# An adaLN attention and expert block: square roots on ScalarE, later bulk loads, an earlier key copy and three more idle products

### What does this kernel compute?

```python
mod = (silu(c) @ wmod).reshape(4, 6, 1, 128)
sa, ca, ga, sb, cb, gb = (mod[:, i] for i in range(6))   # ga, gb: size at least 0.25
h = layernorm(x) * (1 + ca) + sa                  # over 128 features
q, k, v = heads(h @ Wq.T), heads(h @ Wk.T), heads(h @ Wv.T)
scores = q @ k.T / sqrt(8) - slope[h] * abs(i - j)        # causal
x = x + ga * (merge(softmax(scores) @ v) @ Wo.T)
h = layernorm(x) * (1 + cb) + sb
e = argmax(h @ gate_w.T)                          # one of 8 experts per token
x = x + gb * (h + h @ expert_w[e].T)
```

### What was edited?

It has four parts. The first and the last layernorm take the square root of variance plus epsilon on ScalarE; VectorE then takes a reciprocal and one correction step of three instructions, where it had a bit trick and two correction steps. For this ScalarE loads the table of the square root near the start, that of the exponential again at place (1, 0), and that of the square root again near the end; clearing `v_aug` moves from ScalarE to GpSimd, and the load of `c` from SyncE's queue to ScalarE's. The bias and mask rows of the second stack and the inputs of batches 2 and 3, 1 MB in all, are issued behind the first maxima rows, at places (2, 2) and (3, 1). The keys of batch 1 are copied by ScalarE at place (3, 2), right after their product, and the input of batch 1 for its projections at (1, 2), instead of at (4, 0) and (2, 0). The idle products at the start are 13 instead of 10.

```diff
@@ -60,7 +60,7 @@
     RUNS = [(0, 3), (3, 2), (5, 1)]
 
 
-    (FILL_START, FILL_NORM, FILL_AFTER, FILL_PLACE, FILL_TASK, FILL_BOTH) = 10, 2, {"norm1": 1, "key": 7}, 2, 1, 1
+    (FILL_START, FILL_NORM, FILL_AFTER, FILL_PLACE, FILL_TASK, FILL_BOTH) = 13, 2, {"norm1": 1, "key": 7}, 2, 1, 1
     LAG = 4
     AB, BB = 3, 2
     PW = 1280
...
...
@@ -382,7 +388,6 @@
         @block.sync
         def _(sp):
             sp.dma_start(x_sb[:, 0, :, :], x[0].rearrange("(t p) d -> p t d", p=128)).then_inc(loaded_x, 16)
-            sp.dma_start(c_sb[:, :], cT).then_inc(loaded_c, 16)
             sp.dma_start(wmod_sb[:, 0:2 * D], wmod[:, 0:2 * D]).then_inc(loaded_mod, 16)
             sp.dma_start(ident_sb[:, :], ident).then_inc(loaded_ident, 16)
             sp.dma_start(wq_sb[:, :], wqT).then_inc(loaded_wq, 16)
@@ -435,9 +440,6 @@
             fetch_early()
             for dst, src in ((wo_sb[:, :], woT), (gw_sb[:, :], gwT), (order_sb[:, :], order), (ew_in[:, :, :], ewT)):
                 sp.dma_start(dst, src).then_inc(loaded_w, 16)
-            rows(1)
-            sp.dma_start(x_sb[:, 2:B, :, :], x[2:B].rearrange("b (t p) d -> p b t d", p=128))\
-                .then_inc(loaded_x_rest, 16)
 
             for g, k in PLACES:
                 if 0 <= g // 8 + 1 < B and g >= 0:
@@ -469,6 +471,11 @@
                             at = R_HALF * (c % 2) + R_MAX
                             dst = q_stack[n // QUADS % 2][at:at + 2, pair * T:(pair + 1) * T]
                             sp.dma_start(dst, maxT[2 * c:2 * c + 2, n % 2, :]).then_inc(max_rows[n % 2], 16)
+                if (g, k) == (2, 2):
+                    rows(1)
+                if (g, k) == (3, 1):
+                    sp.dma_start(x_sb[:, 2:B, :, :], x[2:B].rearrange("b (t p) d -> p b t d", p=128))\
+                        .then_inc(loaded_x_rest, 16)
                 if batch_at(STORED, g, k, -3, B - 2) is not None:
                     n = g // 8 - 3
 
@@ -519,6 +526,9 @@
                 nc.gpsimd.tensor_tensor(part[2], rest[:, s, :], part[1], ALU.subtract).then_inc(parts_done[s], 1)
 
             nc.gpsimd.memset(idle_sb[:, :].bitcast(f32), 0.0).then_inc(idle_cleared, 1)
+            nc.gpsimd.memset(eps_sb[:, :], EPS).then_inc(eps_ready, 1)
+            for i in range(2):
+                nc.gpsimd.memset(v_aug[:, i, :, :, :], 0.0).then_inc(v_cleared, 1)
             pool.wait_ge(v_cleared, 2)
             nc.gpsimd.memset(v_aug[:, :, :, :, DH:DH + 1], 1.0).then_inc(v_cleared, 1)
             newton_steps(1)
@@ -976,6 +986,11 @@
                 if half:
                     last.then_inc(norm_done, 1)
 
+            def std(n):
+
+                act.wait_ge(variances, n)
+                nc.scalar.activation(deviation[:, :], meanvar[:, :, 1], ACT.Sqrt, bias=eps_sb[:, :]).then_inc(deviations, 1)
+
             def exps(g, k):
                 u = g // 2
                 for par in range(2):
@@ -988,14 +1003,12 @@
                                          bank_of_b(n)[:, 0:WIDTH[k]], ACT.Exp).then_inc(b_emptied, 1)
 
 
-            act.wait_ge(idle_cleared, 1)
-            for i in range(2):
-                if i == 1:
-                    act.wait_ge(loaded_c, 16)
-                    nc.scalar.activation(c_exp[:, :], c_sb[:, :], ACT.Exp, scale=-1.0).then_inc(silu_exp, 1)
-                nc.scalar.activation(v_aug[:, i, :, :, :].rearrange("p t h w -> p (t h w)").rearrange("p (r c) -> p r c", c=256),
-                                     idle_sb[:, :].bitcast(f32).unsqueeze(1).broadcast_to([128, 8, 256]), ACT.Copy)\
-                    .then_inc(v_cleared, 1)
+            act.dma_start(c_sb[:, :], cT).then_inc(loaded_c, 16)
+            act.wait_ge(loaded_c, 16)
+            nc.scalar.activation(c_exp[:, :], c_sb[:, :], ACT.Exp, scale=-1.0).then_inc(silu_exp, 1)
+            act.wait_ge(eps_ready, 1)
+            nc.scalar.activation(table_probe[:, :], eps_sb[:, :], ACT.Sqrt)
+            std(1)
             act.wait_ge(mod_summed, 1)
             nc.scalar.activation(mod_sb[:, 0, :], e_bank[:, 0:B], ACT.Copy).then_inc(mod_ready, 1)
             nc.scalar.activation(mod_sb[:, 1, :], e_bank[:, B:2 * B], ACT.Identity, bias=1.0).then_inc(mod_ready, 1)
@@ -1009,6 +1022,7 @@
                                                  PLACE_BANKS[2 * k + s][at:at + R_HEAD, :], ACT.Copy)\
                                 .then_inc(placed_by_act, 1)
                 if (g, k) == (1, 0):
+                    nc.scalar.activation(table_probe[:, :], eps_sb[:, :], ACT.Exp)
                     act.wait_ge(mod_rest_summed, 1)
                     nc.scalar.activation(mod_sb[:, 2:4, :], b_bank[1][:, 2 * B:4 * B].rearrange("p (j b) -> p j b", j=2), ACT.Copy)
                     nc.scalar.activation(mod_sb[:, 4, :], b_bank[1][:, 4 * B:5 * B], ACT.Identity, bias=1.0)
@@ -1049,14 +1063,14 @@
                     nc.scalar.activation(onehotT[:, :], e_bank[0:E, 0:256].bitcast(bf16), ACT.Copy)\
                         .then_inc(onehot_copied, 1)
                 for name, n in tasks(g, k):
-                    if name not in LATER or n == 0:
+                    if name not in LATER or n < 2:
                         task(name, n)
                 if g < 0:
                     for s in range(2):
                         act.wait_ge(first_rest, s + 1)
                         nc.scalar.activation(parts[:, s, 1, :], rest[:, s, :], ACT.Copy).then_inc(first_split, 1)
                 for name, place in LATER.items():
-                    if batch_at(place, g, k, 1) is not None:
+                    if batch_at(place, g, k, 1, B, 2) is not None:
                         task(name, g // 8 + 1)
                 for places, name, ahead, last in ((N1_END, "norm1", 1, B), (N2_END, "norm2", -1, B - 1)):
                     for half, place in enumerate(places):
@@ -1068,6 +1082,8 @@
                 mine = slice(256 * half, 256 * half + 256)
                 act.wait_ge(last_attn_turned, half + 1)
                 nc.scalar.activation(attnT[:, mine], ATTN_BANKS[half][:, 0:256], ACT.Copy).then_inc(last_attnT, 1)
+            nc.scalar.activation(table_probe[:, :], eps_sb[:, :], ACT.Sqrt)
+            std(2)
             for half in range(2):
                 mine = slice(256 * half, 256 * half + 256)
                 act.wait_ge(last_normed_turned, half + 1)
@@ -1099,39 +1115,33 @@
                 for t in range(TT):
                     last = nc.vector.bn_aggr(meanvar[:, t, :], stats[:, t, :])
                 link(last)
+                if n in (0, len(NORMS) - 1):
+                    edge_root(n)
+                    return
+                link(nc.vector.tensor_scalar(var_eps[:, :], meanvar[:, :, 1], EPS, None, ALU.add))
+                link(nc.vector.tensor_scalar(half_bits[:, :], var_eps[:, :].bitcast(i32), 1, None,
+                                             ALU.logical_shift_right))
+                nc.vector.tensor_scalar(rstd[:, :].bitcast(i32), half_bits[:, :], -1.0, float(0x5F3759DF),
+                                        ALU.mult, ALU.add).then_inc(rsqrt_begun, 1)
+
+            def edge_root(n):
+
+                dve.sem_inc(variances, 1)
                 made = [nc.vector.tensor_scalar(var_eps[:, :], meanvar[:, :, 1], EPS, None, ALU.add)]
                 if n == 0:
 
                     dve.wait_ge(silu_exp, 1)
                     made.append(nc.vector.tensor_scalar(c_exp[:, :], c_exp[:, :], 1.0, None, ALU.add))
                 link(*made)
-                made = [nc.vector.tensor_scalar(half_bits[:, :], var_eps[:, :].bitcast(i32), 1, None,
-                                                ALU.logical_shift_right)]
                 if n == 0:
-                    made.append(nc.vector.reciprocal(c_exp[:, :], c_exp[:, :]))
-                link(*made)
-                last = nc.vector.tensor_scalar(rstd[:, :].bitcast(i32), half_bits[:, :], -1.0, float(0x5F3759DF),
-                                               ALU.mult, ALU.add)
-                if 0 < n < len(NORMS) - 1:
-                    last.then_inc(rsqrt_begun, 1)
-                    return
-                if n == 0:
+                    link(nc.vector.reciprocal(c_exp[:, :], c_exp[:, :]))
                     nc.vector.tensor_tensor(c_silu[:, :], c_exp[:, :], c_sb[:, :], ALU.mult).then_inc(silu_done, 1)
-
-                link(last)
+                dve.wait_ge(deviations, 2 if n else 1)
+                link(nc.vector.reciprocal(rstd[:, :], deviation[:, :]))
                 link(nc.vector.scalar_tensor_tensor(out=newton[:, :], in0=rstd[:, :], scalar=-0.5, in1=rstd[:, :],
                                                     op0=ALU.mult, op1=ALU.mult))
                 link(nc.vector.tensor_tensor(newton[:, :], newton[:, :], var_eps[:, :], ALU.mult))
                 link(nc.vector.scalar_tensor_tensor(out=rstd[:, :], in0=newton[:, :], scalar=1.5, in1=rstd[:, :],
-                                                    op0=ALU.add, op1=ALU.mult))
-
-                root = 0.375 ** 0.5
```

(12 more changed lines are left out.)

### What does the profiler show before the change?

The page is one execution under the profiler, slowest core; times in us unless marked ns, Lnnn a source line. Parts: engine busy times, 40 slices in busy tenths (PEclk is TensorE's granted clock), DMA queues, the critical chain, the costliest instruction groups (busy, mean ns, idle before and its releaser), DMA issues.

```text
span 226.4 us, 6519 instructions
## 1 busy us (share of the span) xinstructions
PE 193.2 (85%) x2239; PEld 122.1 (54%) x2239; DVE 168.3 (74%) x741; ACT 142.4 (63%) x303; POOL 112.7 (50%) x201
## 2 busy tenths in 40 slices
PE   7879996859788888688789999998889999879992
PEld 2535442425444355346345767764466766459892
DVE  3777977867977878999779679799887874003785
ACT  8357326656688686697886565887755679862100
POOL 0221052955595987256238955442676462479000
PEclk9799999985999999999999999999999999999999
DMA  5967994754000338600503467006000000510011
GB/s 133 181 239 248 248 147 149 145 173 109 3 1 4 117 91 219 140 2 4 187 6 143 98 195 130 3 6 232 6 2 5 2 4 3 176 61 3 9 39 46
DMA packets 16944, 21.00 MB, mean 93 GB/s; under 512 B 1912, under 2 KB 13968, under 8 KB 16400
## 3 DMA queue, kind: packets, MB, share of 16 engines
q1 hardware_dynamic: 14512, 18.23, 29.5%
q10 hardware_dynamic: 2400, 2.36, 5.0%
HBM read 13.08 MB, written 7.36 MB: 90 GB/s over the span
## 4 chain that ended last, share of the span: by engine, by line
PE 51%; ACT 21%; DVE 11%; issue 8%; DMA 6%; SPq 3%; ACTq 0%; DVEq 0%
ACT probs L987 14%; PE v_bank L765 12%; PE b_bank L726 9%; PE e_bank L608 8%; PE side L590 5%; PE a_bank L716 4%; DMA q_stack<-maxT 3%; DVE scored L1205 3%; DMA parts_scratch<-parts 2%; PE side L646 2%; SPq L471 2%; DVE picked L1317 2%; PE side L667 1%; PE side L649 1%; DVE stats L1091 1%
## 5 line engine op out<-in xcount | busy, mean ns | idle before, releaser
L1205 DVE CUSTOM_DVE_ANT_0 scored<-a_bank,causal_sb 128x512 bf16<-128x512 f32 (+3 forms) x256 | 111.3, 486 | 26.4 <-PE a_bank L716 25.6
L987 ACT ACTIVATE probs<-b_bank 128x512 f32<-128x512 f32 x178 | 84.4, 523 | 37.8 <-PE b_bank L726 32.6
L726 PE MATMUL b_bank<-q_stack,k_stack 63*128 63x128 bf16 (+2 forms) x414 | 55.4, 246 | 18.7 <-ACT probs L987 10.6
L545 POOL TENSOR_SCALAR_AFFINE_SELECT probs<-probs 128x512 f32<-128x512 f32 x64 | 39.0, 634 | 44.3 <-ACT probs L987 44.3
L716 PE MATMUL a_bank<-k_stack,q_stack 54*128 54x512 bf16 (+3 forms) x256 | 58.5, 308 | 1.4 <-ACT k_stack L1008 0.8
L726 PEld LDWEIGHTS b_bank<-q_stack,k_stack 63*128 63x128 bf16 (+1 forms) x414 | 25.1, 95 | 45.2 <-ACT probs L987 30.8
L765 PE MATMUL v_bank<-probs,v_aug 128*32 128x128 f32 (+2 forms) x896 | 45.0, 328 | 0.5 <-ACT probs L987 0.5
L765 PEld LDWEIGHTS v_bank<-probs,v_aug 128*32 128x32 f32 x896 | 23.4, 111 | 17.1 <-issue 10.8
L608 PE MATMUL e_bank<-ew_gated,masked 128*128 128x128 f32 x192 | 25.0, 280 | 0.0
L608 PEld LDWEIGHTS e_bank<-ew_gated,masked 128*128 128x128 f32 x192 | 22.7, 192 | 1.4 <-issue 0.8
L567 POOL TENSOR_TENSOR masked<-h2T,chosen 128x512 f32<-128x512 f32 x20 | 23.2, 1184 | 0.0
(11 more groups left out here) (177 smaller groups left out, 252.1 us busy)
## 6 DMA issues: line engine op xcount, KB each, us to landing
parts_scratch<-parts SPq DMA_DIRECT2D x8, 384.0 KB, 3.1
chosen<-onehot_scratch SPq DMA_DIRECT2D x3, 1024.0 KB, 4.8
parts_scratch<-parts SPq DMA_DIRECT2D x8, 256.0 KB, 3.1
q_stack<-parts_scratch ACTq DMA_DIRECT2D x3, 384.0 KB, 5.1
q_stack<-parts_scratch SPq DMA_DIRECT2D x3, 384.0 KB, 4.9
k_stack<-parts_scratch SPq DMA_DIRECT2D x3, 384.0 KB, 5.0
k_stack<-parts_scratch ACTq DMA_DIRECT2D x3, 384.0 KB, 5.7
parts_scratch<-parts SPq DMA_DIRECT2D x8, 128.0 KB, 3.1
```

The lines of the kernel that those rows point to most:

```text
L545: nc.gpsimd.affine_select(out=diag, in_=diag, compare_op=ALU.is_ge, fill=0.0, base=0, pattern=[[0, TT], [1, 128]], channel_multiplier=-1)\
L726: return nc.tensor.matmul(bank_of_b(6 * g + 2 * k + h)[:, at:at + cols], k_stack[b % 2][lo:hi, k0:k0 + 128], q_stack[b % 2][lo:hi, q0:q0 + ...
L987: nc.scalar.activation(probs[:, u % 2, 2 * (g % 2) + par, P_AT[k]:P_AT[k] + WIDTH[k]], bank_of_b(n)[:, 0:WIDTH[k]], ACT.Exp).then_inc(b_em ...
L1205: last = nc.vector.tensor_tensor_reduce(out=scored[:, n % 4, at:at + keys], in0=a_bank[n % AB][:, at:at + keys], in1=causal_sb[:, T - keys:T],
```

### How fast was the old version?

| What | Value |
|---|---|
| Time, median of 3 | 226.67 us (226.21 to 226.99) |
| The profiled execution: time, span | 228.16 us, 226.4 us |
| Busy: PE, DVE, ACT, POOL | 85%, 74%, 63%, 50% |
| Granted TensorE clock, 8.70 to 10.20 and 10.20 to 12.00 us | 0.50 and 0.58 |
| Granted TensorE clock, 49 to 52 us | 0.55 |
| First maxima rows: from the last issue (29.50 us) to landing | 5.85 us |
| Keys of batch 1: from the last store issue (43.63 us) to landing | 5.00 us |

### What was expected?

The prediction took latencies, not throughput, to bound the kernel near the change; 0.6 + 1.6 + 0.15 = 2.35 us, taken as 2.2 for imperfect carrying, gave 226.67 - 2.2 = 224.5 us, range 222.8 to 226.4.

### What happened to the run time?

The kernel now needs 1.0% less time.

The changed kernel took 225.19 us (median of 20 runs, 223.8 to 227.33), the kernel before on the same chip 228.06 us (20 runs, 225.84 to 230.98). The ratio is 0.9896, with a 95% interval of 0.9871 to 0.9922; on 226.67 us this is 2.36 us less, or 224.3 us. The profiled execution took 225.54 us, with a span of 223.8 us.

A forecast was written before the change was run, and what follows sets the result against it.

The forecast's parts named there:

- the opening: Start of the kernel, up to the projections: shorter root and no TensorE gap before the projections, counted as 0.6 us.
- two waits in the middle: TensorE's 1.23 us for the first maxima rows and ScalarE's 2.47 us for batch 1's stored keys: 1.6 us together.
- the end: Closing chain: experts hold TensorE to 212.75 us, transposes start at 212.90, so the shorter root brings only 0.15 us.
- a return for the late modulation products: Opening: three more idle products delay modulation to about 6.5 us but close TensorE's gap before 3.4 us of half-clock projections.
- The root itself: Opening: the reciprocal root takes 2.14 us in eleven dependent steps; about 1.3 should do, so 0.7 us may go.
- The first half of the step: Middle: TensorE's 1.23 us wait for the first maxima rows goes, unless its own work binds.
- called it a part: Middle: the moved 1 MB lies ahead of the query store, so part of the gain is given back; no size.
- the wait for the stored keys: Middle: ScalarE's 2.47 us before 49.05 for batch 1's keys; earlier copies let GpSimd and the store start sooner.
- the 0.9 counted: End: about 0.9 us off the root, of which only 0.15 us can be gained.
- The feared way to a slower kernel: Late batch 1 query rows (2 us), late idle products and table loads give 227.6 us; chance of slower 0.08.

### Why the sum of the prediction was right and its parts were not

The prediction was 224.5 us, with 0.6 us from the opening, 1.6 us from two waits in the middle and 0.15 us from the end. The kernel came to 0.9896 of the time before, or 224.3 us on 226.67. That the total agrees is luck: one term was over a us too large, two were too small, and the errors cancelled. The middle brought little, the two ends brought nearly all.

- **The main cause is the square root on ScalarE, at both ends.** With the roots alone (idle products, loads and key copies as before) the kernel took 0.9922 of the time before (0.9874 to 0.9970), which is 1.8 us of the 2.36; the interval is wide, 0.7 to 2.9 us. It is not the clock of these executions alone: at a mean granted clock of 0.984 or 0.985 the spans were 223.0 and 223.1 us in the two executions with the roots alone, and 224.1 to 225.3 us in the six such executions of the kernel before in the same session. The profiles show where two parts lie. Behind the last copy of heads on ScalarE the span had 22.7 us left in both profiles with the old root (22.69 and 22.74) and 22.1 to 22.2 in all six with the new one: 0.5 us. In the opening, where the projections ran at full clock, the first score product came 11.69 us after VectorE's first statistics with the old root, and 11.02 to 11.24 us after them in the six profiles with the new one, whether with 10 or 13 idle products: about 0.6 us. Reloading the table of the exponential takes some 0.3 us back. That places about 0.8 us; where the rest of the 1.8 lies, if it is there, is open. The two roots were not run one by one.

- **The opening, predicted at 0.6 us, brought 1.72 in the profiles, and the clock is the difference.** The prediction counted the half clock over the first projections, but as a return for the late modulation products. They took 3.41 us (8.81 to 12.22) in the profile before, at a granted clock of 0.50 and 0.58, and 1.97 us after, at 1.00, the full 2.4 GHz. TensorE had idled 0.49 and 0.67 us ahead of them before, and neither gap was left after. The prediction gave this to the three added idle products. That is not what the runs showed: with ten products and the rest of the change, and with ten products and the roots alone, the projections also ran at full clock, and the times were 0.9882 (0.9826 to 0.9937) and 0.9922 of before; three products alone gave 0.9969, with an interval that reaches 1.0005. The added products close the first gap and the earlier tiles the second, and in each profile with either one closed the projections ran at full clock; but there is one profile of each kernel, so how often the clock falls in either is open. Over whole executions the mean granted clock was 0.9765 in a later session of the kernel before (22 executions, mean span 225.76 us) and 0.9855 in the changed one (19, 223.37 us). Among those with a clock of 0.984 or 0.985 the mean spans are 225.06 us (8) and 223.45 us (11), so by an estimate across these two sessions some 1.6 us of the gain do not come from the clock, and the rest of the 2.39, about 0.8 us, goes with it. The root itself was rightly sized: 0.7 us were to go, and from the aggregate to the first tile it took 1.90 us instead of 2.56. Its old chain has ten dependent steps in the trace, not the eleven that were counted.

- **The middle, predicted at 1.6 us, brought 0.14 in the profiles: this step failed.** From the first score product to the exponentials behind the key fetch of batch 1 it was 32.38 us before and 32.24 after. Two more profiles with the loads and key copies as before gave 31.62 and 32.46, and one more with both moved gave 31.71, so little or nothing was won, and half a us between two profiles means nothing. The first half of the step was right: the wait of 1.23 us for the first maxima rows went, and the lead of the changed kernel grew from 1.72 us at the first score product to 2.72 at the first product of pass B, though reloading the table of the exponential had taken 0.3 us of it. But the 1 MB was only moved ahead of the next store. The queries of batch 1 landed 5.13 us after their last issue (the pieces of this store had taken 2.3 to 3.2 us before), ScalarE waited 2.39 us for them, where it had not waited, and the key store behind them took 6.60 us to land instead of 5.00. The prediction had named this and called it a part; it was nearly all. With the 1 MB put back ahead of the maxima rows the wait for the queries was gone, the stretch was 31.65 us and the time 0.9912 of before (0.9864 to 0.9959), not to be told from the changed kernel. With the 1 MB behind the key store the lead was 1.48 us larger at the key fetch and was gone by 61 us, the inputs and the fetched keys having landed late: 0.9995 (0.9956 to 1.0034).

- **Why the key store landed late is argued, not shown.** That it was issued only once the queries had landed is not the reason: with the 1 MB issued behind it, and the queries landed early, it was issued at 39.02 us instead of 39.11, since SyncE has the next maxima rows to issue first; but it landed in 5.2 us instead of 6.60. What goes with the long landing is the fetch of the queries, two halves of 384 KB issued by ScalarE and SyncE. Where the queries landed late, both halves were issued within 0.5 us of each other just ahead of the key store, which took 6.60, 6.12 and 7.13 us; in the other five profiles ScalarE's half went about 2 us or more before SyncE's, and the key store took 5.0 to 5.4 us.

- **Both waits were priced by one execution.** The wait for the first maxima rows was 1.23 us in the profile before, and 0.54 and 0.86 in the two other profiles with the loads and key copies as before; the wait for the stored keys was 2.47 us there, and 0.90 and 1.30 in these. The 1.6 us were thus taken from long examples of waits that vary.

- **The early key copies seem to matter beside the moved loads.** Without them, and with the rest of the change, the kernel took 0.9964 of the time before (0.9924 to 1.0005), and the stretch to the key fetch was 33.14 us instead of 32.24. In the prediction they were to shorten the key wait of 2.47 us by letting GpSimd and the store start sooner. Counted from the first score product the store did start 1.4 us sooner (24.16 us behind it instead of 25.58), but its longer landing took that back: the wait was 2.70 us. Whether the single effects add, the intervals do not tell: the roots alone gave 0.0078, and the whole change 0.0026 more, which is within them. The moved loads were not run by themselves.

- **The end, predicted at 0.15 us, brought 0.5.** The prediction read the experts as occupying TensorE to 212.75 us and so holding the transposes, which started at 212.90. The end of such a row is modelled, and the chain that ended last shows the transposes behind normalised tiles, one of which was done at 212.85, and so behind the root. From the aggregate to the first tile it took 2.40 us before (209.84 to 212.24) and 1.68 after (207.76 to 209.44), so 0.7 us went off the root, not the 0.9 counted. Of this 0.5 reached the end of the span: after the change the experts' row says 4.63 us again, the chain runs through it, and the transposes start 4.46 us behind its beginning instead of 4.78. The four transposes, the last two of which had waited for their tiles, took 0.95 us and now 0.60.

- **The feared way to a slower kernel** had its causes: the queries of batch 1 were indeed late (their fetch was issued 23.73 us after the first score product instead of 22.63), the modulation products came at 6.54 us instead of 5.80, and ScalarE had three table loads more. Two of these stood where ScalarE idled: 1.28 us from 3.31, with the root at 5.28; and 1.28 us from 204.92, with the root at 208.23. The third, from 19.32, was on the way: TensorE waited 0.40 us for normalised tiles, and from the first score product to the issue of the first maxima rows it took 11.14 us (14.95 to 26.09) instead of 10.84 (16.67 to 27.51). Against the 0.5 us won at either end this is small.

### What carries over to other kernels?

A short dependent chain at the very start or end of a kernel, in which no other work can hide, is worth shortening even when one engine looks occupied beside it: about 0.5 us came from each. Before a bulk load is moved behind a wait, follow the next transfers on the same queue: here the saved wait of 1.23 us turned into one of 2.39. Before a wait is counted as a gain, look at it in more than one execution: the wait for the stored keys was 0.90 to 2.47 us with the same order of loads and copies. In a grouped row of pipelined products the end is modelled; take the distance between starts, of the next group and of this one, when asking how much the next can move up.

### What did the runs show of the hardware?

- The start of the clock differs from execution to execution. Thirteen idle products of 512 columns at the start took 5.56, 4.93, 4.83, 4.41 and 5.61 us in five profiles, most of them 0.43 us apart; seven of the same kind took 1.67 us a few us later in every one. The clock column prints 1.00 in both places, so at the start of a trace the distance of the products tells more than the column. The Trainium skill says in "TensorE: Matmul & The Clock Gate", in the part on the HAM clock gate, that the number of slow products at a start varies from run to run; the five profiles agree.
- A switch of ScalarE's table cost 1.28 us and no more: the exponential ended at 3.28 us, the load ran from 3.31 to 4.59, and the first square root, a probe of one column, started at 4.60. The Trainium skill gives, in "ScalarE: Activation LUTs", under what a table load costs, 1283 ns for the load and 1380 ns of drain, 2.66 us in all; the load agrees with this trace, the drain does not show in it.
- Landing times depended on what was issued shortly before, whatever the size: the fetched keys, two halves of 384 KB, landed after 5.0 and 5.8 us in the changed kernel, and after 7.5 and 9.0 us with the 1 MB issued shortly before them; the last of the first maxima rows, 2 KB each, took 5.85 us behind the 1 MB in the kernel before.
